# An eleventh split group a round: the last group of CIN layer 2 as high and low parts

### What does this kernel compute?

```python
e = jnp.stack([tbl_0[ids[:, 0]], ..., tbl_31[ids[:, 31]]], axis=1)   # (512, 32, 16)
x0 = h = e
for i in range(3):
    z = (x0[:, :, None, :] * h[:, None, :, :]).reshape(B, F * G, E)  # all pairs of rows
    y = relu(einsum('oc,bce->boe', W[i], z) + b[i][None, :, None])   # 128 rows out
    ...   # layers 0 and 1 keep one half of y and hand the other on as h; layer 2 keeps all
z = jnp.sum(jnp.concatenate(xs, axis=1), axis=2)                     # (512, 256)
h = relu(concatenate([z, dense_ctx], axis=1) @ W_top1 + b_top1)
h = relu(h @ W_top2 + b_top2)
y = h @ W_top3
```

### Which lines change?

The groups that stay whole are now named by layer. Layer 1 keeps groups 1, 4 and 7 whole, layer 2 only 1 and 4. Group 7 of layer 2 so goes through zh, zl and the six fp32r products. It is not in `BY_DVE`, so GpSimd makes its zl, at place 17 of the round, behind the gather of place 16. Its weights move from `w_whole` to the ones that are split at the start into `w_hi` and `w_lo`. All tables of positions and semaphore counts are derived from `is_split`.

```diff
-WHOLE_AT = (1, 4, 7)
+WHOLE_AT = {1: (1, 4, 7), 2: (1, 4)}
 PATTERN = (0, 0, 1, 1, 1, 2, 1, 2, 1, 2, 1, 2, 1, 2, 1, 2, 2, 2)
 BY_DVE = {(2, 0), (2, 3), (2, 6)}
 LOWER_BEHIND = 2
...
 def is_split(layer, g):
-    return layer > 0 and g not in WHOLE_AT
+    return layer > 0 and g not in WHOLE_AT[layer]
```

### What did one profiled run look like?

The page is one execution under the profiler, slowest core; times in us unless marked ns, Lnnn a source line. Parts: engine busy times, 40 slices in busy tenths (PEclk is TensorE's granted clock), DMA queues, the critical chain, the costliest instruction groups (busy, mean ns, idle before and its releaser), DMA issues.

```text
span 549.9 us, 5135 instructions
## 1 busy us (share of the span) xinstructions
PE 486.4 (88%) x1664; PEld 305.8 (56%) x1664; DVE 438.4 (80%) x410; ACT 260.4 (47%) x319; POOL 397.4 (72%) x240
## 2 busy tenths in 40 slices
PE   0042789999999999999999999999999999999787
PEld 0011346565656656665756567565666666666455
DVE  0223779898989898898989897989898988969660
ACT  1110245655555545555463646545556465463421
POOL 5874019898998989797989897898989663747130
PEclk9995899999999999999999999999999999999896
DMA  7699854485866867566667585857667571430000
GB/s 276 150 343 280 282 139 157 177 245 188 222 222 150 300 173 263 153 221 190 205 219 219 187 263 181 211 213 218 225 161 295 148 254 45 162 144 0 1 1 0
DMA packets 33965, 102.86 MB, mean 187 GB/s; under 512 B 6257, under 2 KB 18801, under 8 KB 23570
## 3 DMA queue, kind: packets, MB, share of 16 engines
q1 hardware_dynamic: 29842, 101.47, 57.1%
q0 software_dynamic: 4096, 1.06, 2.0%
HBM read 97.26 MB, written 5.24 MB: 186 GB/s over the span
## 4 chain that ended last, share of the span: by engine, by line
PE 59%; POOL 3%; DVE 2%; ACT 1%; issue 1%; DVEq 0%; ACTq 0%
PE y L492 26%; PE y L504 9%; PE y L485 9%; PE y L486 9%; POOL zl L306 2%; PE top L529 2%; DVE z L409 2%; PE top L522 1%; PE top L520 1%; PE top L521 1%; ACT zh L329 1%; POOL xg L299 1%; DVE zl L423 0%; PE top L534 0%; PE y L510 0%
## 5 line engine op out<-in xcount | busy, mean ns | idle before, releaser
L306 POOL TENSOR_TENSOR zl<-z,zh 128x1024 fp32r<-128x1024 f32 x107 | 256.1, 2397 | 103.9 <-ACT zh L329 102.6
L492 PE MATMUL y<-z,w_whole 128*128 128x512 f32 x512 | 245.3, 608 | 50.0 <-DVE z L409 50.0
L409 DVE TENSOR_TENSOR z<-xb,h 128x1024 f32<-128x1024 f32 x208 | 245.8, 1213 | 0.5
L329 ACT ACTIVATE zh<-z 128x1024 fp32r<-128x1024 f32 x112 | 118.5, 1058 | 151.4 <-DVE z L409 141.2
L492 PEld LDWEIGHTS y<-z,w_whole 128*128 128x128 f32 x512 | 98.1, 194 | 133.8 <-issue 118.2
L299 POOL DMA_INDIRECT xg<-in_table,idx x128 | 140.7, 1099 | 26.5 <-issue 24.4
L485 PE MATMUL y<-zh,w_hi 128*128 128x512 f32 x320 | 132.9, 415 | 4.3 <-ACT zh L329 4.3
L504 PE MATMUL y<-zl,w_hi 128*128 128x512 f32 x320 | 129.5, 494 | 3.8 <-POOL zl L306 3.8
L486 PE MATMUL y<-zh,w_lo 128*128 128x512 f32 x320 | 125.4, 392 | 0.0
L504 PEld LDWEIGHTS y<-zl,w_hi 128*128 128x128 f32 x320 | 60.2, 189 | 50.4 <-issue 37.7
L423 DVE TENSOR_TENSOR zl<-z_psum,zh 128x1024 fp32r<-128x1024 f32 x48 | 58.7, 1223 | 35.5 <-ACT zh L329 35.3
(11 more groups left out here) (29 smaller groups left out, 123.2 us busy)
## 6 DMA issues: line engine op xcount, KB each, us to landing
xb<-xx SPq DMA_DIRECT2D x64, 1024.0 KB, 5.4
xs<-xx SPq DMA_DIRECT2D x64, 256.0 KB, 6.2
xy<-xx SPq DMA_DIRECT2D x16, 512.0 KB, 4.2
xx<-xg SPq DMA_DIRECT2D x32, 128.0 KB
xg<-in_table,idx POOLq DMA_INDIRECT x128, 4.1
z<-in_w_split SPq DMA_DIRECT2D x1, 1280.0 KB, 7.1
wt<-in_wt SPq DMA_DIRECT2D x2, 512.0 KB
xx<-xg SPq DMA_DIRECT2D x32, 32.0 KB
```

The lines of the kernel that those rows point to most:

```text
L306: pool.tensor_tensor(zl_of(layer, t, g), z_of(layer, t, g), zh_of(layer, t, g).bitcast(F32), ALU.subtract).then_inc(s_zl_pool, 1)
L329: act.activation(zh_of(layer, t, g), z_of(layer, t, g), ACT.Copy).then_inc(s_zh, 1)
L409: dve.tensor_tensor(z_of(layer, t, g), many, one.unsqueeze(1).broadcast_to([P, GC, N]), ALU.mult).then_inc(s_z, 1)
L492: step = pe.matmul(acc, w_whole[:, n, j, :], zs[:, j, :], start=g == 0 and j == 0, stop=ends and j == GC - 1)
```

### What were the times without the change?

| | |
|---|---|
| median of 3 runs | 548.34 us (548.13 to 552.59) |
| profiled execution, its own time | 551.74 us |
| its span | 549.9 us |
| TensorE busy | 486.4 us, 88% |
| VectorE busy | 438.4 us, 80% |
| GpSimd busy | 397.4 us, 72% |
| ScalarE busy | 260.4 us, 47% |
| zl by GpSimd | x107, mean 2397 ns |
| zl by VectorE | x48, mean 1223 ns |
| gathers by GpSimd | x128, mean 1099 ns |
| granted TensorE clock, 240 to 480 us | 1.00 |

### What was predicted before the run?

TensorE was taken to bound the middle, VectorE the early rounds. Gains of about 0.5 us in each of three cycles and 0.33 us in each of three last rounds, less about 0.7, 0.6 and some tenths, gave 547.5 us, range 544.5 to 552.5.

### What happened to the run time?

The kernel now needs 3.9% more time.

The changed kernel takes 570.9 us (569.55 to 575.49, 4 runs) against 549.86 us for the kernel before in the same comparison: 1.039 times as long, 95% interval 1.032 to 1.045. The forecast was 547.5 us, within 544.5 to 552.5. The profiled execution took 575.49 us, with a span of 573.6 us.

The account below looks back on a forecast made before the run.

Parts of the forecast that it names:

- What TensorE is relieved of: Splitting layer 2's last group saves TensorE 0.33 us in each of 16 rounds, 5.3 us if TensorE were alone.
- VectorE sets the pace of the early rounds and is left as it was: Early rounds: VectorE sets the starts of GpSimd's rounds, every 28.76 us with 1.49 us waited, and gets nothing off.
- The prediction's sum: Whole run: gains in three cycles and three last rounds, less losses at first dense round, tail and start; net about -1 us.
- GpSimd's round of 28.3 us: With an eighth subtraction, GpSimd's round is eight subtraction-gather pairs of about 3.54 us, which fits into 28.76 us.
- The rival that was named: Rounds with gathers: gathers stay dear, GpSimd's 29.7 us round sets the pace, 554 us; slower by over 1% got 0.13.
- TensorE waits for the new zl: Behind the new group's zh products: TensorE wants zl near 310.7 us, GpSimd has it near 311.3.

### Why was the prediction wrong?

**Main cause.** The forecast was about no change, 547.5 us, and the kernel took 570.9 us against 549.9. The new GpSimd subtraction, 2.48 us a round, stands where VectorE multiplies the rest rows, with both inputs in SBUF. VectorE's multiplication is held until the subtraction has ended: 0.68 us before, 2.82 us after. The z of layer 1 behind it, its zh, and so GpSimd's next round come later by as much: 2.82 - 0.68 = 2.14 us, and an early round went from 28.76 to 30.90 us. In the middle of the run TensorE had set the pace before, with 117.8 us for four rounds; the loop now takes 4 x 30.9 = 123.6 us and sets it there too. With one operand of that multiplication read from PSUM, and nothing else changed, it took 0.67 us beside the subtraction, and the kernel 559.8 us, 11.1 us less; the same edit in the kernel before left 548.8 us. With only an idle GpSimd subtraction of 1.88 us at that place in the kernel before, the kernel took 564.7 us. The Trainium skill, page SBUF — State Buffer, section "Who interferes with whom", has this contention of two SBUF inputs with GpSimd's reads as a rule, and the traces agree with it: 2.82 us with both inputs in SBUF, 0.67 us with one of them in PSUM.

**What TensorE is relieved of: right.** A split group was put at 0.33 us less than a whole one on TensorE, 5.3 us over the run. The products of the new group do follow each other every 0.23 us in the trace after. That was worth nothing, since the loop through VectorE, ScalarE and GpSimd ended last and TensorE waited for it. Before, TensorE had no idle time between 240 and 480 us; after, 2.8 to 3.2 us in each 60 us of that stretch.

**VectorE sets the pace of the early rounds and is left as it was: the step that failed.** The prediction kept VectorE's durations, as the diff gives it no work. The trace before already had the hint: the two z of layer 0, both inputs in SBUF, took 2.73 us where the first met the end of a subtraction, and 2.36 us in an earlier turn, where GpSimd stood idle. The loop of an early round ran over the end of GpSimd's last subtraction, the two z, the rest multiplication, the next z, its zh and back to GpSimd, with 1.49 us of waiting for GpSimd. The constant wait was taken for slack, while it was the tail of a chain that GpSimd itself had started. It is still 1.47 us after the change, in rounds that are 2.1 us longer. The kernel before, with one operand of the rest multiplication in PSUM, shows the same from the other side: a gather took 0.48 us less, GpSimd waited 0.47 us more, and the round stayed as long. The prediction's sum put GpSimd's busy 28.3 us into the 28.76 us of a round and had no term for this wait, nor for a longer operation of VectorE.

**GpSimd's round of 28.3 us: under-sized.** The round's busy part was put at eight pairs of 3.54 us, with the last two gathers as cheap as the others once a subtraction stands between them. They stayed dearer, 1.76 and 1.23 us against 0.96, so that a round without its wait is 30.90 - 1.47 = 29.4 us. That alone is longer than the 28.76 us of the early rounds. A gather's higher price did not come from standing behind another gather, but from a VectorE operation with two SBUF inputs beside it: with one operand of the rest multiplication in PSUM in the kernel before, the second gather took 0.94 us instead of 1.42, still directly behind the first. For the first one, which stands beside the two z of layer 0 in both kernels, this was not tried. With the hold taken away from the changed kernel the rounds took 29.67 us instead of 29.18: 5.9 us, about a quarter of the 23.7 us by which the profiled execution was longer. The rival that was named, gathers that do not get cheaper and 29.7 us a round, had this part nearly right; its 554 us lacked the hold.

**TensorE waits for the new zl: right, but not the cause.** It does, 2.75 us before the products of that zl. The prediction had put the lag at about 0.6 us. With an idle GpSimd subtraction at the same place in the kernel before, where TensorE has no such zl to wait for, the rounds came out at 30.30 us all the same, and the 0.60 us to the changed kernel are the 0.60 us by which that subtraction is shorter.

### What carries over to other kernels?

Before work is given to GpSimd because it has idle time, lay its new operation beside VectorE's timeline and look for VectorE operations whose two inputs are both in SBUF; here each was held for the rest of GpSimd's operation, and of the next one where that followed at once. GpSimd's gathers took longer beside such operations too. An equal short wait in every round is no slack when the engine that waits has started the chain that it waits for. Where an overlap can't be avoided, one operand in PSUM frees VectorE's operation: 0.67 instead of 2.82 us here.

### What did the runs show of the hardware?

- A held VectorE operation did not get its turn between two GpSimd subtractions that follow each other at once: the 64x512 subtraction, 0.69 us when free, took 4.28 us and ended 0.56 us behind the second one. Where a gather followed the subtraction, VectorE went on behind the first.
- The hold ended with GpSimd's operation. The 128x512 multiplication ended 0.54 us behind a subtraction of 2.48 us and 0.55 us behind one of 1.88 us.
- GpSimd's gathers took longer beside VectorE's operations with two SBUF inputs: 1.41 to 1.83 us with one beside them (23 in the kernel before, from 75 us on), and 0.95 to 0.97 us without (72 of them). With one operand of VectorE's multiplication in PSUM 1.42 us became 0.94. In the changed kernel with that operand, two gathers that began 0.27 us ahead of a VectorE operation with two SBUF inputs kept their 0.95 and 0.96 us.
- An idle subtraction of 128x928, both inputs the same words, took 1.73 to 1.89 us, while 128x1024 with different inputs took 2.4 us. By its number of elements alone it would be 2.2 us, an estimate (0.906 x 2.4). Why it is shorter was not tried.
